# Scores of row blocks 4 to 7: the second pass as two 64-row products into two banks

## The edit

For blocks 0 to 3 the code is written anew and issues the same products. For blocks 4 to 7 the score columns are laid so that their middle falls on the border of the two banks. The first pass (high key) is done with all 128 rows for each half of the columns. The second pass (low key) uses the high query alone: for the near half of the columns from rows 0 to 63 (`q_hl`), for the far half from rows 64 to 127, where a new tensor `q_far` holds a second copy of the high query of blocks 4 to 7. The product of the low query and the low key is so left out for these blocks. The two products name different rows of the array and different banks. `q_far` is filled by one more DMA per unit, on whose landing the copy of the keys waits too.

```diff
--- before.py
+++ after.py
@@ -138,6 +138,7 @@
         bias_all = sb("bias_all", [P, H, 2 * P])
         bias_b = [sb(f"bias_{b}", [P, T]) for b in range(B)]
         q_hl = [sb(f"q_hl{b}", [P, T], f32r) for b in range(B)]
+        q_far = [sb(f"q_far{b}", [P, W], f32r) for b in range(B)]
         k_hl = [sb(f"k_hl{b}", [P, 2, T], f32r) for b in range(B)]
         v_raw = [sb(f"v_raw{b}", [P, QB, DH]) for b in range(B)]
         v_hl = [sb(f"v_hl{b}", [P, QB, 2 * DH], f32r) for b in range(B)]
@@ -246,8 +247,7 @@
 
         def scores_at(i):
 
-
-            return P if i == CH else 0
+            return W - P * (i + 1) // 2 if i >= CH else 0
 
         def scores_of(i):
 
@@ -416,10 +416,11 @@
                 for part in range(2):
                     sp.dma_start(q_hl[b][part * DH:(part + 1) * DH, :].bitcast(f32),
                                  k_hl[b][0:DH, part, :].bitcast(f32)).then_inc(q_copied[b], 16)
+                sp.dma_start(q_far[b][DH:P, :].bitcast(f32), k_hl[b][0:DH, 0, W:T].bitcast(f32)).then_inc(q_copied[b], 16)
 
             def place_k(h, b):
 
-                sp.wait_ge(q_copied[b], h * 32 + 32)
+                sp.wait_ge(q_copied[b], h * 48 + 48)
                 sp.dma_start(k_hl[b][0:DH, :, :].bitcast(f32), k_hl[b][DH:P, :, :].bitcast(f32))\
                   .then_inc(k_copied[b], 16)
 
@@ -1474,12 +1475,17 @@
 
 
                 n = P * max(i + 1, 2)
-                at = 0
-                for end in [n] if n <= W else [W - scores_at(i), n]:
+                if i < CH:
                     for part in range(2):
-                        last = pe.matmul(scores_of(i)[:, at:end], q, k_hl[b][:, part, at:end],
-                                         start=part == 0, stop=part == 1)
-                    at = end
+                        last = pe.matmul(scores_of(i)[:, 0:n], q, k_hl[b][:, part, 0:n], start=part == 0, stop=part == 1)
+                else:
+                    near, far_side = scores_of(i)[:, 0:n // 2], scores_of(i)[:, n // 2:n]
+                    pe.matmul(near, q, k_hl[b][:, 0, 0:n // 2], start=True, stop=False)
+                    pe.matmul(far_side, q, k_hl[b][:, 0, n // 2:n], start=True, stop=False)
+
+                    pe.matmul(near, q_hl[b][0:DH, i * P:(i + 1) * P], k_hl[b][0:DH, 1, 0:n // 2], start=False, stop=True)
+                    last = pe.matmul(far_side, q_far[b][DH:P, (i - CH) * P:(i - CH + 1) * P], k_hl[b][DH:P, 1, n // 2:n],
+                                     start=False, stop=True)
                 last.then_inc(scores_ready, 1)
 
             def transpose_probs(h, s, g):
```

## What the kernel has to compute

```python
q = (x @ Wq).reshape(B, T, H, dh).transpose(0, 2, 1, 3)      # B=2, T=1024, H=16, dh=64
k = (x @ Wk).reshape(B, T, H, dh).transpose(0, 2, 1, 3)
v = (x @ Wv).reshape(B, T, H, dh).transpose(0, 2, 1, 3)
logits = jnp.einsum('bhqd,bhkd->bhqk', q, k)
logits = logits + causal[None, None] + _pos_bias(rel_pos_bias, T)[None]
logits = logits / dh
probs = jax.nn.softmax(logits, axis=-1)
out = jnp.einsum('bhqk,bhkd->bhqd', probs, v)
...
x = x + _layernorm(attention(_layernorm(x)))
x = x + _layernorm(experts(_layernorm(x)))
```

## Where the time went without the edit

| | |
|---|---|
| time, median of 3 runs | 791.89 us (790.45 to 791.9) |
| the profiled execution: its time, its span | 792.95 us, 791.2 us |
| TensorE matmuls busy | 696.4 us, 88% of the span |
| TensorE weight loads busy | 614.5 us, 78% |
| VectorE busy | 623.7 us, 79% |
| ScalarE busy | 552.6 us, 70% |
| GpSimd busy | 335.7 us, 42% |
| score products (L1480) | 768, 182.9 us busy |

### Profiler output for the unedited kernel

How to read it: one execution, slowest core, us unless ns; L and a number is a source line. 1 busy time by engine, 2 the same in 40 slices (tenths; PEclk the granted TensorE clock), 3 DMA queues, 4 the chain that set the end, 5 groups by cost and what they waited for, 6 DMA issues and landing times.

```text
span 791.2 us, 17201 instructions
## 1 busy us (share of the span) xinstructions
PE 696.4 (88%) x4466; PEld 614.5 (78%) x4466; DVE 623.7 (79%) x1663; ACT 552.6 (70%) x1305; POOL 335.7 (42%) x417
## 2 busy tenths in 40 slices
PE   4977999999999999999999999999967557899930
PEld 4856888888888898888988888888766445898830
DVE  5665888889888888888888888888887616778736
ACT  2355888788888888888887888888724315878723
POOL 2548743243433434334334344243353770155543
PEclk9998999999999999999999999999996667999975
DMA  8693743646536455364554644546200247699723
GB/s 295 235 298 80 175 127 80 156 87 163 135 67 163 93 150 136 77 159 107 129 136 91 158 121 101 139 91 164 85 2 5 77 133 240 196 339 361 264 84 109
DMA packets 82050, 114.85 MB, mean 145 GB/s; under 512 B 42496, under 2 KB 59392, under 8 KB 79584
## 3 DMA queue, kind: packets, MB, share of 16 engines
q1 hardware_dynamic: 79232, 108.71, 49.8%
q0 software_dynamic: 2496, 5.15, 1.8%
q10 hardware_dynamic: 288, 0.59, 0.3%
HBM read 48.32 MB, written 32.56 MB: 102 GB/s over the span
## 4 chain that ended last, share of the span: by engine, by line
PE 73%; issue 7%; DVE 7%; DMA 4%; ACT 3%; another core or an unknown queue 3%; POOL 2%; SPq 1%; ACTq 0%; POOLq 0%; DVEq 0%
PE out_ps L1513 17%; PE score_ps L1480 16%; PE trans_ps L1495 16%; PE shared_ps L1527 7%; PE shared_ps L1388 2%; DVE pT_lo L1335 2%; PE shared_ps L1390 2%; PE shared_ps L1389 2%; PE score_ps L1388 2%; PE score_ps L1390 2%; PE score_ps L1389 1%; PE out_ps L1429 1%; PE trans_ps L1388 1%; PE out_ps L1594 1%
## 5 line engine op out<-in xcount | busy, mean ns | idle before, releaser
L832 ACT ACTIVATE probs<-score_ps,row_min 128x128 f32<-128x128 f32 (+7 forms) x256 | 190.2, 743 | 54.0 <-DVE row_min L1088 53.8
L853 ACT ACTIVATE pT_hi<-trans_ps 128x512 fp32r<-128x512 f32 (+3 forms) x384 | 185.3, 492 | 45.8 <-PE trans_ps L1495 34.1
L1088 DVE CUSTOM_DVE_ANT_0 score_ps<-score_ps,bias 128x128 f32<-128x128 f32 (+7 forms) x256 | 194.6, 760 | 27.3 <-PE score_ps L1480 24.1
L1101 DVE TENSOR_TENSOR pT_lo<-trans_ps,pT_hi 128x512 fp32r<-128x512 f32 (+3 forms) x384 | 201.7, 552 | 17.7 <-ACT pT_hi L853 17.6
L1495 PE MATMUL trans_ps<-ident,probs 128*128 128x128 f32 x1152 | 190.8, 275 | 3.2 <-DVE pT_lo L1101 1.8
L1480 PE MATMUL score_ps<-k_hl,q_hl 128*128 128x512 f32 (+2 forms) x768 | 182.9, 352 | 7.3 <-DMA k_hl<-k_hl 5.7
L640 POOL TENSOR_TENSOR acc<-acc,head_out 128x512 f32<-128x512 f32 x64 | 83.1, 1298 | 220.6 <-DVE head_out L1121 220.5
L1495 PEld LDWEIGHTS trans_ps<-ident,probs 128*128 128x128 f32 x1152 | 137.5, 141 | 27.4 <-DVE pT_lo L1101 11.9
L1513 PE MATMUL out_ps<-pT_hi,v_hl 128*128 128x512 f32 (+2 forms) x384 | 156.8, 409 | 1.1 <-DVE pT_lo L1101 1.1
L1480 PEld LDWEIGHTS score_ps<-k_hl,q_hl 128*128 128x128 f32 x768 | 134.7, 189 | 27.7 <-DMA k_hl<-k_hl 5.9
L1513 PE MATMUL out_ps<-pT_lo,v_hl 128*128 128x512 f32 (+2 forms) x384 | 133.4, 348 | 0.0
(11 more groups left out here) (252 smaller groups left out, 1175.7 us busy)
## 6 DMA issues: line engine op xcount, KB each, us to landing
q_hl<-k_hl SPq DMA_DIRECT2D x64, 256.0 KB, 3.7
k_hl<-k_hl SPq DMA_DIRECT2D x32, 512.0 KB, 4.4
v_raw<-v_scratch SPq DMA_DIRECT2D x32, 256.0 KB, 4.6
split_scratch<-normed_rows SPq DMA_DIRECT2D x16, 512.0 KB, 5.3
k_hl<-split_scratch SPq DMA_DIRECT2D x16, 512.0 KB
rows_scratch<-wv SPq DMA_DIRECT2D x16, 455.0 KB, 6.4
v_scratch<-probs SPq DMA_DIRECT2D x12, 512.0 KB, 5.0
normed_rows<-in_W_halves SPq DMA_DIRECT2D x16, 256.0 KB, 4.0
```

What stands on the lines that cost most here:

```text
L832: act.activation(probs[s % 4][:, 0:n], scores_of(s % QB)[:, 0:n], ACT.Exp, bias=row_min[:, s:s + 1], scale=-1.0, accum_out=row_sum[:, s:s ...
L853: act.activation(pT_hi[c][:, CH * g:CH * g + m, q * P:(q + 1) * P], trans_ps[k % 2][:, 0:m * P].rearrange("p (m q) -> p m q", q=P), ACT.Co ...
L1088: dve.tensor_tensor_reduce(out=ps, in0=ps, in1=bias_b[b][:, T - n:T], scale=1.0, scalar=3e38, op0=ALU.add, op1=ALU.min, accum_out=row_min[ ...
L1101: dve.tensor_tensor(pT_lo[c][dst], trans_ps[k % 2][:, 0:m * P].rearrange("p (m q) -> p m q", q=P), pT_hi[c][dst], ALU.subtract).then_inc(p ...
```

## Expected

The prediction took TensorE to bound the attention loop: 24 us won from removed columns, less 5 for weight loads and 3 for the extra copy, gave 16 us won and 776 us, range 767 to 806.

## Timing with the edit

Change in run time: +1.8%.

The changed kernel took 805.07 us (median of 8 runs, 803.92 to 806.35) against 790.45 us before (8 runs, 788.41 to 791.9): ratio 1.0183, 95% interval 1.0168 to 1.0198. It is 14.6 us slower.

What follows compares the result with a forecast made beforehand.

Steps and rivals of the forecast that it cites:

- TensorE bounds the loop: Attention loop: TensorE, busy 99.98 of 100 us, is the bound; score-product changes move the end nearly one to one.
- The pair streams side by side and takes away 0.76 us of streaming a unit: Second pass, blocks 4 to 7: half-array products running side by side remove 1,664 columns, 0.76 us a unit.
- The gain follows one to one, 24 us: Whole loop: the removed score columns shorten the time nearly one to one, 24 us over 32 units.
- The weight loads of the pair cost 5 us, and the changes of rows nothing: Blocks 4 to 7: a pair's two loads must hide behind one product, 0.15 us a unit, 5 us; no change term.
- The strongest way to a slower kernel: TensorE empties its pipeline at full-array/64-row changes: 0.16 us each, two a block, 41 us against 24, 809 us; slower 0.31.
- the likeliest case: Whole kernel: 24 us of streaming less 5 for loads and 3 for the copy, 16 us won, 776 us; faster 0.60.
- The extra copy costs 3 us in the loop: Third query copy delays the key copy by 0.5 us; with the time won it uses up 1.1 us slack, 3 us lost.

## Review

### Why the prediction was wrong

**The main cause.** The change made the kernel 14.6 us slower (805.07 against 790.45) because each block from 4 on now changes from 128-row to 64-row products and back, and the two changes cost TensorE 0.35 us together (0.347, 0.345 and 0.348 us in blocks 4, 5 and 6, whatever the width), while the halved second pass saves it 0.15 to 0.23 us. With the second pass put back to 128 rows and all else of the change kept, the kernel took 793.74 us against 793.19 for the kernel before. With both 64-row products on the same rows, and then the same products reordered so that four changes fell in a block instead of two, it took 834.78 and 879.01 us, and each block grew by 0.39 us from the one to the other.

**TensorE bounds the loop.** Right in the main: it was busy 99.98 of 100 us before and 100.00 after, and 12.8 of the 14.6 us are the growth of the unit (the work of one head and one batch row) from 16.268 to 16.669 us, 32 times.

**The pair streams side by side and takes away 0.76 us of streaming a unit.** Right in the mechanism: both 64-row products start in the same instant (418.08 us in the trace) and with both on the same rows the unit was 0.75 us longer. The Trainium skill (page "TensorE: Matmul & The Clock Gate", Part 3, on packing small matmuls) says that small products placed in different tiles of the array run concurrently. By that page, the trace agrees: the two starts are equal to 0.01 us.

**The gain follows one to one, 24 us.** Wrong in size, even without any cost of the changes. With three 128-row products a block instead of four, which is the streaming of an ideal pair without a change of rows, the kernel gained 10.4 us (6.2 to 14.7), by its unit 11.3. Two waits took the rest. In block 7 TensorE already waited for VectorE's low part of the transposed probabilities, about 0.17 us (1.086 us from the first score product to the transposes, against four steps of 0.23); with a product of 0.23 us fewer the transposes came no earlier, 1.089 us after the first product. And in every second unit the first scores came to wait for the copy of the keys, 0.32 us, that is 0.16 a unit or 5 us in all.

**The weight loads of the pair cost 5 us, and the changes of rows nothing.** This is the step that failed. The sum held 0.15 us a unit for the two loads of a pair, taken to hide behind the 128-row product before them, and no term for the change between 128 and 64 rows; the three blocks 4 to 6 alone paid 1.04 us a unit for it (3 x 0.347) and block 7 another 0.30. The loads started with their own products, as did the load behind the pair (416.03 and 416.44), though a load among 128-row products, or among 64-row products, starts one product ahead. A product of 512 columns keeps the next one off for 0.23 us if both have as many rows and its own load was done ahead. It was 0.32 to 0.33 us if a change follows, 0.34 if its own load was exposed, and 0.42 to 0.44 with both. So of the 0.20 us of a change some 0.11 are the load that is no longer hidden. The other 0.09 I take for the time until the earlier products have come out of the array, which is only argued. The Trainium skill (page "TensorEngine Tiling (Array Packing)", Key Properties) says that changing the tiling mode drains TensorE. The trace agrees in so far as every change held up the next product; whether it is a drain that did so, no run here shows. The runs give the price, 0.17 to 0.20 us a change.

**The strongest way to a slower kernel** was this one: two changes a block at 0.16 us each, 809 us. That a change costs TensorE time was right. That its price came close, 0.32 us a block against the measured 0.35, was in part luck: the 0.16 us were the time by which a product outlasts the start of the next, while the change by itself costs 0.09 us and the exposed load, which was not in it, the 0.11 us that brought the sum near. The time came out lower than 809 mainly since in block 7 the costs of the pair fell in part into the 0.17 us a unit that TensorE had waited there before, 5 us in all. That 805 us lie within the range given, 767 to 806, says little, as the forecast was for a faster kernel. What went wrong is the weight: this case was held to be the less likely one, and the sum of the likeliest case held no cost of a change at all, though the kernel before has no 64-row product in its trace from which to take it as nil.

**The extra copy costs 3 us in the loop.** Not so in the changed kernel: with the copy and the new layout alone the unit was 16.259 us, 16.268 before. The working had much in it that was right. The key copy, whose slack was put at 1.1 us, had landed 0.99 us ahead of the scores in every second unit and 1.36 in the others, and the extra copy put it off by 0.63 us, where 0.5 was put down. It cost nothing because no time was won: with 0.52 us won in blocks 4 to 6, in the run with three 128-row products a block, the slack was gone, and TensorE waited.

The account of a unit then closes: 4 x 0.347 us for the changes, less 0.76 us of streaming, less 0.17 us that the wait in block 7 absorbs, is 0.46 us; 0.401 was measured, the remainder being that block 7's pair showed 0.30 instead of 0.347. The other 1.8 us were not traced to one cause. In the profiles the first two units took 39.25 us together against 36.75 before, where 0.8 us more was to be expected; with 128-row products and the copy kept they took 38.66, so most of this does not come from the 64-row products. The mean granted clock of TensorE from 47 to 80 us, as a share of full speed, was 0.79 and 0.84 in these two profiles against 0.90 before, each a single execution.

### What to carry to other kernels

A pair of row-packed products (products on different rows of the array, side by side) has to save more than the change of rows costs, here 0.35 us for entering and leaving. I estimate that at some 830 columns (steps of 0.15 us for 320 columns and 0.23 us for 512 make 0.42 ns a column). A single pair of 320 to 512 columns between 128-row products, as here, saved 0.15 to 0.23 us and lost. By these figures packed products are worth gathering into long runs, with every product of the run on the same number of rows; no run here tried it. And before counting on a saving on the busiest engine, look for the places where it already waits for another: what is won in the same block can go whole into that wait, and a change that uses up the wait can look like a gain there. Look also for the copy that has slack only as long as nothing is won: three 128-row products instead of four saved 0.52 us a unit in blocks 4 to 6, and 0.16 of it went into waiting for the keys.

### What the runs showed that I had not expected

- Weight loads run ahead of the product in a steady stream of either kind (415.54 for 415.74 with 128 rows, 415.88 for 416.11 with 64 rows on the same rows), and never across a change between the two kinds.
- A change costs much the same in either direction and at any width from 320 to 512 columns: with the order alternating, each block grew by 0.39 us for two more changes, and it was 0.42 to 0.44 us from the second product of 512 columns to the third, to the fourth and to the transposes, instead of 0.23. The first product, whose load was done ahead, kept the second off for 0.32.
- The two loads of a pair on different rows start together (416.03 both), whereas two loads for the same rows stand 0.11 us apart.
- Putting the costly pair in block 7 alone cost nothing that could be measured (ratio 1.0016, 0.9996 to 1.0036), since the wait for VectorE there hid it.
- A wait can stand under "issue" in the profile: with three 128-row products a block the first scores of every second unit started 0.12 us after the key copy had landed, in 13 of 14 units, and the profile named the copy once.
